# Layer 1: a second buffer for the keys, and loops over pairs of graphs

### What is the reference?

```python
mask = jnp.where(adj[0] == 0, jnp.float32(NEG), jnp.float32(0.0))
q, k, v = jnp.split(x @ in_proj_w.T + in_proj_b, 3, axis=-1)      # then split into 4 heads of 32
scores = jnp.einsum('bhnd,bhmd->bhnm', q, k) / jnp.sqrt(jnp.float32(D))
attn = jax.nn.softmax(scores + mask[None, None], axis=-1)
out = jnp.einsum('bhnm,bhmd->bhnd', attn, v)                      # then heads side by side
x = _layernorm(x + out @ out_w.T + out_b)
```

### What was edited?

There are two buffers of keys, used by the graphs in turn. The keys of the next graph go into the other buffer, head 0 in tile 8, head 1 in tile 9, head 2 in tile 10 and head 3 in tile 11 of a graph, after that tile's loads of queries. Before, all four heads were loaded in tile 15, each after one head's load of queries. So that the buffer is known when the program is built, TensorE and SyncE now go through graph 0, then three times through a loop over two graphs, then graph 7. In each graph TensorE loops over pairs of tiles up to tile 13 and has tiles 14 and 15 written out (before: one loop from tile 4 to tile 125 of all 128); SyncE loops over pairs up to tile 7 and has tiles 8 to 15 written out. On SyncE the values of waits that depend on loop counters are put into spare registers first. ScalarE, VectorE and GpSimd are as before, and so are the matrix products and the number of bytes moved.

The core of the diff:

```diff
-        keys = sb("keys", [STACK, HEADS, N], F32R)
+        keys = pair(sb, "keys", [STACK, HEADS, N], F32R)
...
+                spares = [sp.alloc_register(f"l1_spare{k}") for k in range(2)]
+
+                def ahead(*values):
+
+                    for spare, value in zip(spares, values):
+                        if not static(value):
+                            sp.reg_mov(spare, sp.to_reg(value))
+                    return [value if static(value) else spare for spare, value in zip(spares, values)]

                 def load_q(i, h):
+                    at = i
+                    read, = ahead((i - 1) * (2 * HEADS) + (2 * h + 2))
                     if not (static(i) and i == 0):
-                        sp.wait_ge(scored, i * (2 * HEADS) + (2 * h + 2 - 2 * HEADS))
+                        sp.wait_ge(scored, read)
...
-                def load_keys(b, h):
+                def load_keys(b, buf, h):
 
                     for third in range(3):
                         src = dram["stacks"][b * NT:(b + 1) * NT, third, 1, h * HD:(h + 1) * HD] if static(b) else \
                             dram["stacks"][bass.ds(b * NT, NT), third, 1, h * HD:(h + 1) * HD]
-                        sp.dma_start(keys[third * HD:(third + 1) * HD, h, :].rearrange("d (t n) -> d t n", n=P).bitcast(F32),
+                        sp.dma_start(keys[buf][third * HD:(third + 1) * HD, h, :].rearrange("d (t n) -> d t n", n=P).bitcast(F32),
                                      src.rearrange("t d n -> d t n")).then_inc(keys_loaded[h], 16)
...
+                def step(b, nt, p, head=None, buf=None, first_of=False):
...
                         if h == HEADS - 1 and not (static(i) and i >= TILES - 2):
-                            load_mask(i + 2, p)
+                            load_mask(i + 2, p, nt + 2)
                         if not (static(i) and i == TILES - 1):
                             load_q(i + 1, h)
-                        if load_after:
-                            load_keys(b + 1, h)
+                    if head is not None:
+                        load_keys(b + 1, 1 - buf, head)
                     if first_of and not (static(b) and b == 0):
                         load_v(b)
-                def graph(b, last=False):
+                def graph(b, buf, last=False):
                     step(b, 0, 0, first_of=True)
                     step(b, 1, 1)
                     if static(b) and b == 0:
-                        for nt in range(2, NT - 2):
+                        for nt in range(2, NT // 2):
                             step(b, nt, nt % 2)
                     else:
-                        with sp.Fori(1, NT // 2 - 1) as g:
+                        with sp.Fori(1, NT // 4) as g:
                             for p in range(2):
                                 step(b, g * 2 + p, p)
-                    step(b, NT - 2, 0)
-                    step(b, NT - 1, 1, load_after=not last)
+                    for nt in range(NT // 2, NT):
+                        head = nt - NT // 2
+                        step(b, nt, nt % 2, None if last or head >= HEADS else head, buf)
 
                 for h in range(HEADS):
                     load_q(0, h)
-                    load_keys(0, h)
+                    load_keys(0, 0, h)
                     if h == 0:
-                        load_mask(0, 0)
-                load_mask(1, 1)
+                        load_mask(0, 0, 0)
+                load_mask(1, 1, 1)
                 load_v(0)
-                graph(0)
-                with sp.Fori(1, B - 1) as b:
-                    graph(b)
-                graph(B - 1, last=True)
+                graph(0, 0)
+                with sp.Fori(0, B // 2 - 1) as two:
+                    graph(two * 2 + 1, 1)
+                    graph(two * 2 + 2, 0)
+                graph(B - 1, 1, last=True)
...
-                def score(i, h, half):
-
+                def score(b, buf, nt, h, half):
+
+                    i = b * NT + nt
                     if half == 0:
                         pe.wait_ge(q_loaded[h], i * 48 + 48)
-                        pe.wait_ge(keys_loaded[h], (i // NT) * 48 + 48)
+                        pe.wait_ge(keys_loaded[h], b * 48 + 48)
                     if not (static(i) and i == 0 and h == 0):
                         pe.wait_ge(part_done, i * (2 * HEADS) + (2 * h + half - 1))
                     for bank in range(2):
                         at = half * HALF + bank * BANK
-                        last = nc.tensor.matmul(scores[:, at:at + BANK], q[:, h, :], keys[:, h, at:at + BANK],
+                        last = nc.tensor.matmul(scores[:, at:at + BANK], q[:, h, :], keys[buf][:, h, at:at + BANK],
                                                 start=True, stop=True)
...
-                def step(i, p):
-
+                def step(b, buf, nt, p):
+
+                    i = b * NT + nt
+                    close = static(nt) and nt == NT - 1
                     for h in range(HEADS):
-                        ahead = (i, h + 2) if h < 2 else (i + 1, h - 2)
+                        ahead = (b, buf, nt, h + 2) if h < 2 else (b + 1, 1 - buf, 0, h - 2) if close else (b, buf, nt + 1, h - 2)
                         more = not (static(i) and i == TILES - 1 and h >= 2)
...
+                def graph(b, buf, begin=0):
+                    for nt in range(2 * begin):
+                        step(b, buf, nt, nt % 2)
+                    with pe.Fori(begin, NT // 2 - 1) as g:
+                        for p in range(2):
+                            step(b, buf, g * 2 + p, p)
+                    for nt in (NT - 2, NT - 1):
+                        step(b, buf, nt, nt % 2)
+
                 for h in range(2):
                     for half in range(2):
-                        score(0, h, half)
-                for i in range(4):
-                    step(i, i % 2)
-                with pe.Fori(2, TILES // 2 - 1) as g:
-                    for p in range(2):
-                        step(g * 2 + p, p)
-                step(TILES - 2, 0)
-                step(TILES - 1, 1)
+                        score(0, 0, 0, h, half)
+                graph(0, 0, begin=1)
+                with pe.Fori(0, B // 2 - 1) as two:
+                    graph(two * 2 + 1, 1)
+                    graph(two * 2 + 2, 0)
+                graph(B - 1, 1)
```

More of the change, by code:

```diff
@@ L1647, in _ @@
             def _(sp):
+                spares = [sp.alloc_register(f"l1_spare{k}") for k in range(2)]
[4 more added lines that the diff above has]
+                    return [value if static(value) else spare for spare, value in zip(spares, values)]
                 def load_q(i, h):
+                    at = i
+                    read, = ahead((i - 1) * (2 * HEADS) + (2 * h + 2))
                     if not (static(i) and i == 0):
-                        sp.wait_ge(scored, i * (2 * HEADS) + (2 * h + 2 - 2 * HEADS))
+                        sp.wait_ge(scored, read)
                     for third in range(3):
-                        src = dram["stacks"][i, third, 0, h * HD:(h + 1) * HD] if static(i) else \
-                            dram["stacks"][bass.ds(i, 1), third, 0, h * HD:(h + 1) * HD].rearrange("a d n -> (a d) n")
+                        src = dram["stacks"][at, third, 0, h * HD:(h + 1) * HD] if static(at) else \
+                            dram["stacks"][bass.ds(at, 1), third, 0, h * HD:(h + 1) * HD].rearrange("a d n -> (a d) n")
                         sp.dma_start(q[third * HD:(third + 1) * HD, h, :].bitcast(F32), src).then_inc(q_loaded[h], 16)
-                def load_keys(b, h):
+                def load_keys(b, buf, h):
                     for third in range(3):
@@ L1660, in load_keys, with load_mask @@
                             dram["stacks"][bass.ds(b * NT, NT), third, 1, h * HD:(h + 1) * HD]
-                        sp.dma_start(keys[third * HD:(third + 1) * HD, h, :].rearrange("d (t n) -> d t n", n=P).bitcast(F32),
+                        sp.dma_start(keys[buf][third * HD:(third + 1) * HD, h, :].rearrange("d (t n) -> d t n", n=P).bitcast(F32),
                                      src.rearrange("t d n -> d t n")).then_inc(keys_loaded[h], 16)
-                def load_mask(i, p):
+                def load_mask(i, p, nt):
+                    at = nt % NT
+                    free, = ahead((i - 1) * (2 * HEADS))
                     if not (static(i) and i < 2):
-                        sp.wait_ge(part_done, (i - 1) * (2 * HEADS))
-                    sp.dma_start(mask[p][:], row(dram["mask1"], i % NT)).then_inc(mask_loaded[p], 16)
+                        sp.wait_ge(part_done, free)
+                    sp.dma_start(mask[p][:], row(dram["mask1"], at)).then_inc(mask_loaded[p], 16)
                 def load_v(b):
                     for g in range(GROUPS):
+                        at = b * NT + g * BLOCKS
+                        read, = ahead(b * (NT * GROUPS) + (g + 1 - GROUPS))
                         if static(b):
```

(23 more changed lines are left out.)

### What does the profiler show before the change?

One profiled execution on the slowest core, in us unless ns is written; L12 is line 12 of the kernel. 1 busy time (PEld: TensorE's weight loads), 2 busy tenths in 40 slices (PEclk: granted clock), 3 DMA queues, 4 the chain that ended last, 5 costly groups with the idle time before them and its releaser, 6 DMA issues.

```text
span 3286.5 us, 110093 instructions
## 1 busy us (share of the span) xinstructions
PE 3197.4 (97%) x35734; PEld 2733.8 (83%) x35734; DVE 2728.0 (83%) x6167; ACT 2709.9 (82%) x3857; POOL 671.8 (20%) x1551
## 2 busy tenths in 40 slices
PE   6999999999999969999999999999999999999999
PEld 5899999999999957888887887887887887887887
DVE  6877777777777748888888888888888888888887
ACT  6677777777777749998998998998998998998997
POOL 3544444444444430000000000000000000000000
PEclk9999999999999989999999999999999999999999
DMA  7989888888888852123114114114114114114111
GB/s 243 304 250 275 235 260 250 263 254 247 269 232 271 239 133 79 54 64 95 56 52 103 54 53 103 57 54 103 52 54 103 53 59 104 52 52 103 54 53 37
DMA packets 505236, 446.23 MB, mean 136 GB/s; under 512 B 52784, under 2 KB 461872, under 8 KB 488752
## 3 DMA queue, kind: packets, MB, share of 16 engines
q1 hardware_dynamic: 505136, 445.20, 46.6%
HBM read 325.19 MB, written 119.80 MB: 135 GB/s over the span
## 4 chain that ended last, share of the span: by engine, by line
PE 57%; DMA 3%; SPq 2%; issue 1%; DVE 1%; ACT 0%; POOLq 0%; POOL 0%; DVEq 0%
PE l_blocks_ L1785 27%; PE l_av_ L1801 14%; PE l_scores_ L1769 14%; DMA l_keys_<-kept_stacks 3%; PE l_misc_ L1816 2%; SPq L1654 1%; SPq L1661 1%; PE l_misc_ L1810 0%; DVE l_t_ L1909 0%; SPq L1667 0%; SPq L1685 0%; ACT l_t_ L1861 0%; SPq L1677 0%; DMA l_q_<-kept_stacks 0%; SPq L1689 0%
## 5 line engine op out<-in xcount | busy, mean ns | idle before, releaser
L1909 DVE CUSTOM_DVE_ANT_0 l_t_<-l_scores_,l_mask_ 128x1024 f32<-128x1024 f32 x1024 | 1222.0, 1214 | 54.0 <-PE l_scores_ L1769 19.4
L1785 PE MATMUL l_blocks_<-c_ident,l_t_ 128*128 128x128 f32 x8192 | 1171.8, 275 | 3.0 <-ACT l_pt_ L1866 2.9
L1785 PEld LDWEIGHTS l_blocks_<-c_ident,l_t_ 128*128 128x128 f32 x8192 | 917.5, 140 | 263.7 <-ACT l_pt_ L1866 175.6
L1861 ACT ACTIVATE l_t_<-l_t_,l_neg_max_ 128x2048 f32<-128x2048 f32 x512 | 1024.3, 2001 | 23.9 <-DVE l_neg_max_ L1915 23.9
L1866 ACT ACTIVATE l_pt_<-l_blocks_ 128x512 f32<-128x512 f32 x1536 | 855.1, 591 | 199.4 <-PE l_blocks_ L1785 198.9
L1769 PE MATMUL l_scores_<-l_keys_,l_q_ 96*128 96x512 f32 x2048 | 732.7, 439 | 35.9 <-DMA l_keys_<-kept_stacks 34.3
L1801 PE MATMUL l_av_<-l_pt_,l_v_ 128*32 128x128 f32 x16384 | 552.8, 276 | 0.0
L520 PE MATMUL l_av_<-l_xv_,l_pt_ 128*128 128x128 f32 x4096 | 521.7, 276 | 0.0
L1920 DVE COPY l_pt_<-l_blocks_ 128x512 f32<-128x512 f32 x512 | 354.1, 692 | 185.4 <-PE l_blocks_ L1785 185.4
L520 PEld LDWEIGHTS l_av_<-l_xv_,l_pt_ 128*128 128x128 f32 x4096 | 489.4, 192 | 0.1
L1801 PEld LDWEIGHTS l_av_<-l_pt_,l_v_ 128*32 128x32 f32 x16384 | 416.2, 109 | 85.8 <-issue 85.6
(11 more groups left out here) (91 smaller groups left out, 2246.6 us busy)
## 6 DMA issues: line engine op xcount, KB each, us to landing
l_adj_<-adj SPq DMA_DIRECT2D x128, 1024.0 KB, 6.0
l_mask_<-kept_mask SPq DMA_DIRECT2D x128, 512.0 KB, 3.3
kept_stacks<-l_qk_ SPq DMA_DIRECT2D x384, 128.0 KB, 3.6
kept_xt<-l_prep_ SPq DMA_DIRECT2D x127, 256.0 KB, 6.1
l_q_<-kept_stacks SPq DMA_DIRECT2D x1536, 16.0 KB, 1.7
l_keys_<-kept_stacks SPq DMA_DIRECT2D x96, 256.0 KB, 5.4
kept_x1v<-l_x1v_ SPq DMA_DIRECT2D x128, 128.0 KB, 4.1
l_q_<-kept_xt SPq DMA_DIRECT2D x124, 128.0 KB, 2.2
```

The costliest lines, as they stand in the source:

```text
L1785: last = nc.tensor.transpose(blocks[:, (g % 2) * BANK + k * P:(g % 2) * BANK + (k + 1) * P], t[:, h, m * P:(m + 1) * P], c["ident"][:])
L1861: nc.scalar.activation(t[:, h, :], t[:, h, :], ACT.Exp, bias=neg_max[:, h:h + 1], accum_out=row_sum[p][:, h:h + 1]).then_inc(prob_done, 1)
L1909: nc.vector.tensor_tensor_reduce(out=t[:, h, cols], in0=scores[:, cols], in1=mask[p][:, cols], scale=1.0, scalar=-3.0e38, op0=ALU.add, op1 ...
```

### How fast was the old version?

| what | before |
|---|---|
| time, median of 3 runs | 3288.72 us (3288.29 to 3289.68) |
| the profiled execution's own time | 3288.41 us |
| its span in the trace | 3286.5 us |
| busy share PE, DVE, ACT, POOL | 97%, 83%, 82%, 20% |
| mean granted TensorE clock | 0.992 of full speed |
| transfers of keys | 96 of 256 KB, 5.4 us from issue to landing (median) |
| time DMA of keys in the chain that ended last | 3% of the span |

### Faster or slower?

The kernel needs nearly the same time, 0.24% less.

| what | before | after |
|---|---|---|
| time, median of 12 runs each | 3290.65 us (3288.03 to 3295.77) | 3283.33 us (3278.43 to 3286.64) |
| ratio | | 0.9976, 95% interval 0.9967 to 0.9985 |
| span of the profiled execution | 3286.5 us | 3281.0 us |
| instruction transfers on queue q8, whole span | 25 | 75 |

The kernel is 7.3 us faster. The forecast was 3273 us, 15.7 us less than before, and the time lies inside the range given all the same; the size is what was missed, by more than half. The likeliest outcome named, faster by over 0.2%, came true narrowly: the measured 0.24% has an interval of 0.15 to 0.33%.

What follows compares the result with a forecast made beforehand. The prediction took TensorE to bound the kernel, waiting for keys only at changes of graph. From 3288.7 us it took off 18.6 us for seven changes and added 3 us for jumps: 3273 us, between 3267 and 3287.

Steps and rivals of the forecast that it cites:

- The likeliest outcome named: Whole kernel: faster by over 0.2%, chance 0.76, against 0.13 for within 0.2% and 0.11 for slower.
- The removal of the waits for keys: At the seven changes of graph on TensorE: each costs 2.65 us, and all 18.6 us should go.
- Moving the transfers to tiles 8 to 11: The same bytes move in tiles 8 to 11, where DMA engines are mostly idle and SyncE has slack.
- One reading: At a change of graph: next keys are requested when a head's last scores are made, half a tile before they are wanted.
- The jumps back of TensorE: In TensorE's loop over two graphs: three jumps back over a body of 32 tiles add 3 us, a guess.
- The arithmetic of waits from two counters: TensorE, graphs 1 to 7: if no longer hidden, 0.3 us per tile costs 33.6 us, giving 3304 us; slower had chance 0.11.

### Why was the prediction wrong in its size?

**The removal of the waits for keys: right.** The prediction took the price of a change of graph from the period (2.65 us over 16 tiles of 15.81 us) and not from the idle time, and made it 18.6 us for seven. The traces have 19.1 us before and none of it after. With TensorE's loop over two graphs written out, and all else as changed, the kernel took 3272.5 us against 3290.3 us before, 17.8 us less: what the second key buffer is worth by itself. Moving the transfers to tiles 8 to 11 showed no price, as forecast: graphs 2, 4 and 6 make them too and keep 15.80 us there.

One reading was off without harm to the sum: the keys weren't requested when the last scores of a head were made, but some 8 us later. From the timeline before, with the last scores of head 0 in graph 0, a store of an earlier tile, and the request of the next keys of head 0:

```profile
1718.70 0.71 PE L1769 MATMUL l_scores_<-l_keys_,l_q_ 96*128 96x512 f32 x2
...
1725.70 0.37 SPq L1689 DMA_DIRECT2D out<-l_normed_  x1
...
1728.45 1.39 SPq L1661 DMA_DIRECT2D l_keys_<-kept_stacks  x3
```

The scores ended at 1719.4 us. SyncE issues in the order of its program, and the store, which waits for VectorE's result, and two loads stood before the keys. So part of the lateness that the second buffer cured was SyncE's order; whether another order alone would have helped wasn't tested.

**The jumps back of TensorE: the step that failed.** A jump back is the branch from the end of a loop to its start. The prediction put "3 us, a guess, on the jumps" and counted three of them. A loop of three turns jumps back twice, and those two jumps, at the starts of graphs 3 and 5, cost 5.1 and 6.2 us, 11.2 us together, which is most of what the second buffer gave. This is the main cause of the small gain. Removing both jumps took 10.8 us off the median (3283.3 to 3272.5 us); leaving one took it to 3276.7 us, with a single stall; writing out SyncE's loop in place of TensorE's left the time as it was (3282.7 us). It isn't the second buffer or the nesting either: the kernel before, with nothing changed but TensorE's loop made eight tiles long instead of two, stalled at each of its 13 jumps back and took 89.4 us longer.

The trace before could have warned that its short loop says nothing of the price of a long one. The kernel before jumps back after every two tiles without a trace of it in the period of 15.80 us, and from 1300 to 3200 us only 4 packets of instructions came in on queue q8, which carries TensorE's code: its loop stayed loaded. The new loop spans the code of eight tiles, four for each of two graphs, and after the change 54 packets came in during that time. The Trainium skill says on its page "Runtime: NRT & Kernel Launch", in the section on instruction fetch mechanics, that an engine's instruction memory is refilled in blocks of 16 KiB, that this reaches ahead only in sequence, and that a taken branch to code no longer held must wait for a DMA. This case's traces agree: the packets are of 16 KB (0.88 MB in 54), code that runs straight on arrives without a wait (49 packets and no wait of TensorE, with the loop written out), and a jump back over eight tiles' code leaves TensorE idle for 2.9 to 3.6 us where the DMA share is 0.14 to 0.18.

**The clock behind the jump: not in the prediction at all.** Behind the two stalls of 3.4 us the granted clock was 0.59 in the mean of 4.2 us and 0.50, the level of 1.2 GHz, over 5.5 us, and the products of that time took up to 1.8 times as long (eight transposes 1.97 us in place of 1.09 us). Of the 11.2 us, 6.9 us are idle time, and 4.4 us are the slower work behind it. With SyncE's loop written out and TensorE's kept, one execution shows the parts separately: a jump with 3.24 us of idle time after which the clock stayed at 1.00 cost 3.3 us in all, and one with 3.50 us and a fall of the clock 5.2 us. Before the change TensorE's idle time at a change of graph came in pieces of at most 1.8 us, and the clock read 1.00 in the rows around them. The Trainium skill's page "TensorE: Matmul & The Clock Gate", in its part on the clock gate, has the same two levels, with the lower one for an idle engine; the trace agrees, with 0.50 and 1.00 in its rows.

**The arithmetic of waits from two counters: hidden in the even graphs, as held, and open for 1.1 us in the odd ones.** It was named as the strongest way to a slower kernel, at 0.3 us for each of 112 tiles (96, in fact, as graph 7 stands outside the loop over two graphs). The tiles of graphs 2, 4 and 6, whose values come from two counters, run at 15.80 us, as before. In the first dozen tiles of graphs 1, 3 and 5 every other one takes about 15.84 us, and one in each graph 16.0 us, 1.1 us in all. The even graphs form their values in the same way and show nothing of it, and with TensorE's loop over two graphs written out it is gone; its cause is open.

Together: the forecast sum took 18.6 us off and added 3 us; the traces have 19.1 us gone and 12.4 us come in, 11.24 us for two jumps and 1.13 us for longer tiles, which leaves 6.7 us, and 7.3 us by the medians.

### What carries over to other kernels?

When a change turns one short loop into a loop over a longer stretch of code, count the jumps back and price each as a stall; look in the profile at whether instruction transfers go on while the old loop runs, which tells whether it stayed loaded. If the new loop has few turns, write it out: here that gave back 10.8 us, and the code that then ran straight on showed no wait of TensorE. Read the price of a stall from the period of the work around it, since idle time alone misses the slower clock that may follow.

### What was not expected of the hardware?

With TensorE's single loop made eight tiles long, a jump back that met busy DMA engines (a share of 0.82 or more) left TensorE idle for 5.8 to 7.0 us in place of 2.9 to 3.5 us. Length alone doesn't tell whether a stall brings the clock down: with SyncE's loop written out one of 3.24 us left it at 1.00 and one of 3.50 us brought it down, and in the kernel with eight tiles' loop one of 2.92 us did too (0.69 in the 5 us behind it).
